# A joined projection stage in two attention layers, and the order of heads in the expert block's self attention

**Profile.** One profiled execution on the slowest core, in us unless ns is written; L12 is line 12 of the kernel. 1 busy time (PEld: TensorE's weight loads), 2 busy tenths in 40 slices (PEclk: granted clock), 3 DMA queues, 4 the chain that ended last, 5 costly groups with the idle time before them and its releaser, 6 DMA issues. The chain is left out here.

```text
span 2404.1 us, 44599 instructions
## 1 busy us (share of the span) xinstructions
PE 2066.4 (86%) x17629; PEld 1438.3 (60%) x17629; DVE 1358.7 (57%) x3398; ACT 1327.5 (55%) x2088; POOL 100.6 (4%) x335
## 2 busy tenths in 40 slices
PE   5499999945844799799999999999994559999997
PEld 3377777723632467577777777777772326666663
DVE  4588888865442521555555545545545556666662
ACT  3499999931312733355555555555552326676763
POOL 1000000000011200000000000000000310000000
PEclk9699999976875989899999999999996669999997
DMA  6411111103232011000000000000000631111110
GB/s 216 168 58 53 53 56 54 46 14 114 80 102 89 4 36 35 36 1 1 1 1 1 1 1 1 2 1 1 1 1 10 228 117 60 52 59 54 58 37 13
DMA packets 50709, 115.32 MB, mean 48 GB/s; under 512 B 6476, under 2 KB 26732, under 8 KB 50508
## 3 DMA queue, kind: packets, MB, share of 16 engines
q1 hardware_dynamic: 44172, 82.25, 11.0%
q0 software_dynamic: 6336, 30.28, 3.6%
HBM read 81.71 MB, written 30.80 MB: 47 GB/s over the span
## 5 line engine op out<-in xcount | busy, mean ns | idle before, releaser
L2316 ACT ACTIVATE a_prT<-bank 128x512 f32<-128x512 f32 (+1 forms) x448 | 232.7, 565 | 328.0 <-PE bank L2225 327.8
L1488 DVE CUSTOM_DVE_ANT_0 a_attn_junk<-wide,a_mask 128x801 f32<-128x801 f32 (+1 forms) x256 | 247.0, 992 | 125.5 <-PE wide L1319 124.1
L1431 ACT ACTIVATE a_attn_prT<-bank 128x512 f32<-128x512 f32 (+1 forms) x448 | 237.2, 566 | 119.7 <-PE bank L1336 98.3
L2341 DVE CUSTOM_DVE_ANT_0 a_sc<-wide,a_zeros 128x1024 f32<-128x1024 f32 (+1 forms) x256 | 243.1, 988 | 91.8 <-PE wide L2211 91.8
L1777 DVE CUSTOM_DVE_ANT_0 a_attn_sc<-wide,a_mask 128x801 f32<-128x801 f32 (+1 forms) x256 | 252.9, 989 | 18.4 <-PE wide L1631 16.2
L1647 PE MATMUL bank<-ident,a_attn_sc 128*128 128x128 f32 x1664 | 244.9, 276 | 15.3 <-ACT a_attn_prT L1736 14.1
L1647 PEld LDWEIGHTS bank<-ident,a_attn_sc 128*128 128x128 f32 x1664 | 198.8, 141 | 62.6 <-issue 42.7
L2225 PE MATMUL bank<-ident,a_sc 128*128 128x128 f32 x1664 | 231.2, 277 | 1.5 <-ACT a_prT L2316 1.5
L2225 PEld LDWEIGHTS bank<-ident,a_sc 128*128 128x128 f32 x1664 | 185.4, 141 | 54.4 <-issue 28.1
L1742 ACT ACTIVATE a_attn_sc<-a_attn_sc,a_attn_nmx 128x1601 f32<-128x1601 f32 x128 | 209.6, 1638 | 8.5 <-DVE a_attn_nmx L1783 8.5
L2211 PE MATMUL wide<-a_kT,a_qT 64*128 64x512 f32 (+1 forms) x1024 | 211.0, 529 | 0.0
(11 more groups left out here) (432 smaller groups left out, 2800.7 us busy)
## 6 DMA issues: line engine op xcount, KB each, us to landing
a_ks<-a_k_parts SPq DMA_DIRECT2D x128, 225.1 KB
a_proj_ctxb<-in_ctxT SPq DMA_DIRECT2D x12, 832.0 KB, 5.1
a_k_parts<-a_proj_kp POOLq DMA_DIRECT2D x24, 416.0 KB, 5.7
a_v_rows<-a_proj_vb POOLq DMA_DIRECT2D x8, 936.0 KB, 8.4
a_vs<-a_v_rows SPq DMA_DIRECT2D x32, 234.0 KB
a_q_stack<-a_proj_qp POOLq DMA_DIRECT2D x18, 256.0 KB, 4.4
a_qx<-a_q_stack SPq DMA_DIRECT2D x128, 36.0 KB
ctxT<-in_ctxT SPq DMA_DIRECT2D x4, 832.0 KB, 12.7
```

Source lines behind the costliest of these rows:

```text
L1431: act.activation(prT[0:keys, u % PRT, kt:kt + m, :], bank_of(s, f"W{g}")[0:keys, 0:m * S].rearrange("p (t q) -> p t q", q=S), ACT.Exp).the ...
L1488: dve.tensor_tensor_reduce(junk[:, n % 2, 0:w], S_WIDE[n % 2][:, 0:w], mask(qt, at, w), 1.0, LOWEST, ALU.add, ALU.max, mx[:, p % 2, qt, e, ...
L2316: copy = lambda out, src: act.activation(out, src, ACT.Copy)
L2341: dve.tensor_tensor_reduce(sc[:, s % 2, h, at:at + w], S_WIDE[h][:, 0:w], zeros[:, 0:w], 1.0, LOWEST, ALU.add, ALU.max, mx[:, s % 2, h, p: ...
```

**Old kernel.**

- median of 3 runs: 2402.89 us (2401.49 to 2403.2)
- profiled execution, its own time: 2405.89 us
- span of its trace: 2404.1 us, granted TensorE clock 0.911 of full
- layer 1: first projection matmul / first score matmul: 18.98 us / 97.26 us
- layer 4: first projection matmul / first score matmul: 1882.54 us / 1960.68 us
- layer norm's last write of xnT, layer 1 / layer 4: begins at 12.52 us / 1869.79 us, 0.69 us long
- expert block: first and last score matmul: 731.9 us / 821.6 us
- stores of one projection stage in layer 1 or 4: 12 of 416.0 KB (keys), 4 of 936.0 KB (values), 9 of 256.0 KB (queries)
- one context batch: 832.0 KB
- DMA in the busiest fortieth of the span: 216 GB/s at a mean busy share of 0.6

**Reference program.**

```python
def masked_attention(x, ctx, mask):            # L0 and L3, 16 heads of 8
    q, k, v = split(ln(x) @ Wq.T + bq), split(ctx @ Wk.T + bk), split(ctx @ Wv.T + bv)
    s = einsum('bhqd,bhkd->bhqk', q, k) / sqrt(8)
    s = s + mask * -1e9                        # L0;  L3: where(mask == 0, -1e9, s)
    return merge(softmax(s) @ v) @ Wo.T + bo

def self_attention(x):                         # first half of the expert block of L1
    q, k, v = split(ln(x) @ w_qkv)
    return merge(softmax(q @ k.T / sqrt(8)) @ v) @ w_proj

x = x + masked_attention(ln(x), ctx, mask0); x = x + ffn0(ln(x))
x = x + wide_attention(ln(x), ctx)                       # one head of 128
y = ln(x); y = y + self_attention(y); x = x + y + experts(ln(y))
x = x + pair_attention(ln(x), ctx);    x = x + ffn2(ln(x))
x = x + masked_attention(ln(x), ctx, mask3); x = x + ffn3(ln(x))
```

**Change tried.** Layers 1 and 4 get one stage, `project_stage`, that works by key chunks of 416 columns: ScalarE writes the first part straight from PSUM and the second from the remainder, VectorE makes the remainder and evacuates values, GpSimd makes the third part, and SyncE issues the stores. The bias and the passes over the masks are steps of VectorE within it. The layer norm stage issues the loads of context (layer 1), masks and padding rows without waiting for them; layer 4 reads the resident context. The self attention keeps `split_project_stage` but takes its pairs in groups of four heads through all batches, and all four output projections come at the end.

```diff
--- before.py
+++ after.py
-def layernorm_stage(core, name, src, dst, dstT=None, affine=None, loads=()):
+def layernorm_stage(core, name, src, dst, dstT=None, affine=None, loads=(), ahead=()):
...
             for tile, dram in loads:
                 sp.dma_start(tile, dram).then_inc(loaded, 16)
                 n += 1
+            for tile, dram, sem in ahead:
+                sp.dma_start(tile, dram).then_inc(sem, 16)
             if n:
                 sp.wait_ge(loaded, 16 * n)
...
             dve.wait_ge(added, B)
-def masked_head_layer(core, name, acc, mask, maskT, qkv_w, qk_bias, v_bias, wot, bo, late_loads=()):
+def project_stage(core, name, w, bias, scale, src, src_in, ck, k_rows, q_rows, v_rows, row=None, mask_work=()):
     nc = core.nc
+    blocks = len(src)
+    cols = src[0].shape[1]
+    kts, n_ck = cols // P, cols // ck
+    groups = [(g, min(4, kts - g)) for g in range(0, kts, 4)]
+    ng = len(groups)
+    total = blocks * n_ck
...
+    K_BANK, V_BANK, Q_BANK = core.bank[0:3], core.bank[3:6], core.bank[6:8]
+    with ExitStack() as ctx:
...
+        @block.sync
+        def _(sp):
+            sp.wait_ge(qpart3, 2)
+            for j in range(3):
+                for i in range(3):
+                    sp.dma_start(q_rows(j, i), qp[:, j, :]).then_inc(q_stored, 16)
+            for i in range(blocks):
+                sp.wait_ge(v_evac, ng * (i + 1))
+                sp.wait_ge(ones_in, 1)
+                sp.dma_start(v_rows(i), vb[:, i % 2, :, :]).then_inc(v_stored[i], 16)
+                sp.wait_ge(part3, n_ck * (i + 1))
+                for rows, j in k_rows(i):
+                    sp.dma_start(rows, kp[:, i % 2, j, :]).then_inc(k_stored[i], 16)
+            sp.wait_ge(q_stored, 16 * 9)
+            for i in range(blocks):
+                sp.wait_ge(v_stored[i], 16)
+                sp.wait_ge(k_stored[i], 16 * len(k_rows(i)))
+
+        @block.tensor
+        def _(pe):
+            for c in range(2):
+                pe.matmul(Q_BANK[c][:, :], w[:, 0, :], half(core.xnT, c), start=True, stop=True).then_inc(q_ready, 1)
+            for i in range(blocks):
+                if src_in:
+                    pe.wait_ge(src_in[i], 16)
+                for c in range(n_ck):
+                    n = n_ck * i + c
+                    if n >= 3:
+                        pe.wait_ge(rested, n - 2)
+                    pe.matmul(K_BANK[n % 3][:, 0:ck], w[:, 1, :], src[i][:, c * ck:(c + 1) * ck],
+                              start=True, stop=True).then_inc(k_ready, 1)
+                    if c < ng:
+                        m = ng * i + c
+                        kt, size = groups[c]
+                        if m >= 3:
+                            pe.wait_ge(v_evac, m - 2)
+                        for j in range(size):
+                            ins = pe.matmul(V_BANK[m % 3][:, j * P:(j + 1) * P], src[i][:, (kt + j) * P:(kt + j + 1) * P],
+                                            w[:, 2, :], start=True, stop=True)
+                        ins.then_inc(v_ready, 1)
+                if row and i == 0:
+                    pe.wait_ge(spread, 1)
+                    pe.wait_ge(q_evac, 2)
+                    pe.matmul(Q_BANK[0][:, 0:D], bvb[:, :], row[1], start=True, stop=True).then_inc(blended, 1)
+
+        @block.scalar
+        def _(act):
+            def first_part(n):
+                i = n // n_ck
+                act.wait_ge(k_ready, n + 1)
+                if i >= 2 and n % n_ck == 0:
+                    act.wait_ge(k_stored[i - 2], 16 * len(k_rows(i - 2)))
+                act.activation(part(n, 0), K_BANK[n % 3][:, 0:ck], ACT.Identity, bias=bias[:, 1:2]).then_inc(part1, 1)
+
+            def second_part(n):
+                act.wait_ge(rested, n + 1)
+                act.activation(part(n, 1), left(n), ACT.Copy).then_inc(part2, 1)
+
+            for c in range(2):
+                act.wait_ge(q_evac, c + 1)
+                act.activation(half(qp[:, 0, :], c), half(qf, c), ACT.Copy).then_inc(qpart1, 1)
+            for n in range(total + 1):
+                if n < total:
+                    first_part(n)
+                if n == 1:
+                    for c in range(2):
+                        act.wait_ge(qrest, c + 1)
+                        act.activation(half(qp[:, 1, :], c), half(qf, c), ACT.Copy).then_inc(qpart2, 1)
+                if n >= 1:
+                    second_part(n - 1)
+
+        @block.gpsimd
+        def _(pool):
+            for c in range(2):
+                pool.wait_ge(qpart2, c + 1)
+                pool.tensor_tensor(half(qp[:, 2, :], c), half(qf, c), half(qp[:, 1, :], c), ALU.subtract).then_inc(qpart3, 1)
+            for n in range(total):
+                pool.wait_ge(part2, n + 1)
+                pool.tensor_tensor(part(n, 2), left(n), part(n, 1), ALU.subtract).then_inc(part3, 1)
+
+        @block.vector
+        def _(dve):
+            for c in range(2):
+                dve.wait_ge(q_ready, c + 1)
+                dve.tensor_scalar(half(qf, c), Q_BANK[c][:, :], bias[:, 0:1], scale, ALU.add, ALU.mult).then_inc(q_evac, 1)
+            dve.memset(vb[:, :, :, :].rearrange("p k h (t d) -> p (k h t) d", d=VCOLS)[:, :, 8:9], 1.0).then_inc(ones_in, 1)
+            if row:
+                dve.tensor_scalar(bvb[:, :], core.ones[:, :], row[0], None, ALU.mult).then_inc(spread, 1)
+            for c in range(2):
+                dve.wait_ge(qpart1, c + 1)
+                dve.wait_ge(q_evac, c + 1)
+                dve.tensor_tensor(half(qf, c), half(qf, c), half(qp[:, 0, :], c), ALU.subtract).then_inc(qrest, 1)
+            for i in range(blocks):
+                for c in range(n_ck):
+                    n = n_ck * i + c
+                    dve.wait_ge(part1, n + 1)
+                    if i >= 2:
+                        dve.wait_ge(part3, n - 2 * n_ck + 1)
+                    dve.scalar_tensor_tensor(left(n), K_BANK[n % 3][:, 0:ck], bias[:, 1:2], part(n, 0), ALU.add,
+                                             ALU.subtract).then_inc(rested, 1)
+                    if c < ng:
+                        m = ng * i + c
+                        kt, size = groups[c]
+                        dve.wait_ge(v_ready, m + 1)
+                        if i >= 2 and c == 0:
+                            dve.wait_ge(v_stored[i - 2], 16)
+                        if m < 1:
+                            dve.wait_ge(ones_in, 1)
+                        out = vb[:, i % 2, :, kt * VCOLS:(kt + size) * VCOLS].rearrange("p h (t d) -> p t h d", d=VCOLS)[:, :, :, 0:8]
+                        dve.tensor_copy(out, V_BANK[m % 3][:, 0:size * P].rearrange("p (t h d) -> p t h d", t=size, h=HEADS)).then_inc(v_evac, 1)
+                if row and i == 0:
+                    dve.wait_ge(blended, 1)
+                    dve.tensor_tensor(line[:, :], Q_BANK[0][:, 0:D], row[2], ALU.add).then_inc(row_in, 1)
+                    dve.wait_ge(row_in, 1)
+                    dve.tensor_tensor(row[3][:, :, :], row[3][:, :, :], line[:, :].unsqueeze(1).broadcast_to([P, TT, D]),
+                                      ALU.add).then_inc(row_in, 1)
+                if i < len(mask_work):
+                    for step in mask_work[i]:
+                        step(dve).then_inc(masked, 1)
...
+def masked_head_layer(core, name, ln, acc, replaced):
+
+
+    nc, inp = core.nc, core.inp
     k_parts = nc.dram_tensor(name + "_k_parts", (B, HEADS, 3, 8, SCP), BF16, kind="Internal").ap()
     q_stack = nc.dram_tensor(name + "_q_stack", (HEADS, 3, 3, 8, B * S), BF16, kind="Internal").ap()
     v_rows = nc.dram_tensor(name + "_v_rows", (B, P, HEADS, KT * VCOLS), F32, kind="Internal").ap()
-    STACK, RING, V_RING = 72, 6 if maskT else 4, 3
+    STACK, RING, V_RING, LAST_ROW = 72, 6 if replaced else 4, 3, MAX_ROW + 6
     half = (SC + 1) // 2
     with ExitStack() as ctx:
...
-        split_project_stage(core, name + "_proj", qkv_w, qk_bias, 8.0 ** -0.5, True, k_parts, q_stack, v_rows, clear, late_loads)
-        bias_stage(core, name + "_bias", acc, v_bias, wot, bo)
+        vs = sb("vs", [P, V_RING, 4, KT * VCOLS])
+        mask_in = core.sem(name + "_mask_in")
+        loads = [(w[:, :, :], inp[name + "_w"]), (wot[:, :], inp[name + "_wot"]), (cols[:, :], inp[name + "_cols"]),
+                 (bo[:, :], inp[name + "_bo"].partition_broadcast(P))]
+        with ExitStack() as inner:
+            if replaced:
+                seen = core.sb(inner, name + "_seen", [P, 2, SC], I32)
+                seenT = core.sb(inner, name + "_seenT", [P, KT, S], I32)
+                src_in = None
+                spans = k_words[STACK:LAST_ROW, :].rearrange("p (r e c) -> p r e c", e=2, c=half)
+                ahead = [(seen[:, :, :], inp["mask3"].rearrange("(t p) k -> p t k", p=P), mask_in),
+                         (seenT[:, :, :], inp["mask3T"].rearrange("(t p) q -> p t q", p=P), mask_in)]
+                ahead += [(spans[:, :, e, :], inp["a3_pad"][:, e, :].unsqueeze(1).broadcast_to([LAST_ROW - STACK, RING // 2, half]),
```

(104 more changed lines are left out.)

57 lines of the change are left out of this document (21 added, 36 removed).

**Predicted.** It took one SyncE queue's transfers to bound the new stages of layers 1 and 4, and load waits the expert block's first pairs. Savings of 21, 28 and 17 us, less 1 us, sum to 65 us: 2338 us, range 2316 to 2362.

**After the run.** Faster: a run takes 3.0% less time than it did.

The changed kernel takes 2329.49 us (median of 4 runs, 2327.34 to 2330.60) against 2402.45 us before: a ratio of 0.9695, 95% interval 0.9679 to 0.9712, or 73 us less. The profiled execution took 2328.94 us with a span of 2327.2 us, 76.9 us shorter than the span before.

| stretch of the trace | before, us | after, us | difference |
|---|---|---|---|
| start to the first key load of layer 1 | 90.9 | 62.6 | -28.3 |
| expert block, statistics of the norm before the self attention to those of the norm behind it | 684.2 to 837.1 | 655.5 to 788.0 | -20.4 |
| layer 4, table load of its norm to its first key load | 1863.1 to 1954.5 | 1814.1 to 1874.7 | -30.8 |
| layer 4, first to last score matmul | 378.3 | 381.0 | +2.7 |

What follows compares the result with a forecast made beforehand.

Steps and rivals of the forecast that it cites:

- The main mechanism: Layers 1 and 4: overlapping the chain of stages saves 21 and 28 us; expert block: fewer pairs wait for loads, 17 us.
- The rate of the transfers in layer 1: Projection stage of layer 1: an estimated 260 GB/s through one SyncE queue, lasting about 62 us from the first load.
- the step that two buffers hold the later batches back: Projection stages of layers 1 and 4: two buffers hold batches three and four back until stores land; no separate size given.
- about 16 MB through one queue: Layers 1 and 4: one SyncE queue carries some 16 MB in each stage, loads ahead of stores, about 62 us.
- attention's key loads from 70 us in layer 1 and 28 us less in layer 4: First key loads at 70 us in layer 1 and 1926 us in layer 4, 21 and 28 us less.
- Queries were to start right behind the norm: Layers 1 and 4: queries start right behind the layer norm, near 14 us and 1871 us.
- the seven steps from the second pair to the ninth: Expert block: only the first two pairs wait for loads, so seven steps take about 15.5 us, 17 us less.
- 1 us against the change for the output steps: Expert block: the output steps in the drain give back little of the gain, say 1 us.
- The sum: Whole kernel: savings in layers 1 and 4 and the expert block, less the output steps, come to 65 us.

**Why the prediction was right.**

The prediction said 2338 us within 2316 to 2362, and the time is 2329.49 us. The main mechanism held in each of the three places, layers 1 and 4 and the expert block. The rate of the transfers in layer 1 was taken too low, the step that two buffers hold the later batches back fell, and smaller effects were missed.

**What made the kernel faster.** In layers 1 and 4 the joined stage overlaps what had been a chain within each context batch. With the earlier stages put back in layer 4 alone, though the resident context and the loads ahead stayed, batches came 11.1 to 11.9 us apart again at a DMA share of 0.56 to 0.60, and the kernel took 2356.02 us, 26.5 us more. Nearly half of that lies behind the last key stores, where their landing, the mask pass (which had stood ahead of the projections before the change) and the bias followed one another; the finer chunks, the other engines and the missing stages were not tried one by one, and layer 1's earlier stages were not put back alone. In the expert block the order of heads is the whole gain: with the order alone put back the kernel took 2350.45 us, and the block 152.9 us, as before the change, against 132.5 us in the changed kernel.

**Layers 1 and 4: the rate was mis-sized.** The prediction saw that, once computing overlaps, about 16 MB through one queue set the end, and priced them at an estimated 260 GB/s: attention's key loads from 70 us in layer 1 and 28 us less in layer 4. The stage of layer 1 moved 310 GB/s, and 374 GB/s in the fullest stretch of its stores, and the key loads began at 62.6 us. So 28.3 us came back there and not 21 us; in three other traces with the same stage the key loads began at 63.3 to 65.6 us, which leaves 25 us or more. Layer 4's stage moved 270 GB/s, near the estimate, and gave 30.8 us and not 28 us. The trace before had a better source for the rate than the 216 GB/s of its busiest fortieth, a stretch of layer 4 in which loads of the context and stores ran together (the last three columns are the granted clock, the busy share of the DMA engines and their GB/s):

```profile
1900.00:1920.00 20.00, 15.70 (x67) 11.05 (x65) 9.78 (x22) 9.65 (x12) 4.32 (x8) 0.77 0.90 296
```

At 296 GB/s the 16.4 MB of layer 1's stage would take an estimated 55 us, and they took 53 us. That the transfers bound the new stage is borne out from three sides. With four buffers all batches were computed ten microseconds earlier, and the kernel took 2329.19 us, the same. With 2.36 MB more to store besides, it took 2333.9 us, 4.7 us longer by the medians, though the intervals overlap. And when the projections waited for the loads, the DMA engines stood still for 7 us and more, and the kernel took 2351.42 us, 21.9 us more. Whether the DMA engines or the one queue that SyncE issues on set the rate was not separated, as no run used a second queue. The Trainium skill's page "DMA: Bandwidth & Descriptors", section "Specifications", states a limit of about 358 GB/s for HBM per core and 435 GB/s for the fabric; this trace has 374 GB/s over 9 us and 398 GB/s over 9.5 us, above the first and below the second, so here the measured rates count. By the page's 358 GB/s, an estimate for the 16.4 MB of layer 1's stage would be 46 us, where it took 53 us.

**Layers 1 and 4: the buffers.** The prediction also had the two buffers hold batches three and four back until stores land. The waits are there, 9.43 and 4.35 us on ScalarE in layer 1, but they cost little: with four buffers they are gone, and the first key load came at 61.4 us, 1 to 4 us earlier than in the traces with two. The stores were only queued earlier, and the end of the transfers hardly moved.

**Layer 4: the start.** Queries were to start right behind the norm. In layer 1 they did, at 13.58 us; in layer 4 they came 3.1 us after xnT, the norm's transposed output, was done, because SyncE was still issuing the padding loads, 6.28 us for two of them, and the block ends only when every engine is through its own list. These loads took a median of 12.2 us to land, and from 1824 to 1834 us the DMA engines moved only 194 GB/s at a busy share of 0.85.

**The expert block.** The prediction put the seven steps from the second pair to the ninth at 15.5 us where they had taken 32.7 us, and they take 14.5 us: 18.2 us of the block's 20.4 us. It counted 1 us against the change for the output steps, which now all run at the end. Taken out of the stream of pairs they gained more: the pairs from the ninth to the last took 43.8 us and not 50.0 us, while the drain from the last score matmul to the next norm took 18.7 us, 3.2 us longer than before. With the old order and the output steps left at the end, the block was as long as before the change, so without the order nothing is gained in sum. TensorE's granted clock belongs to this gain: 0.50, or 1.2 GHz, while it waited for loads, and 1.00, or 2.4 GHz, from 726 us on once pairs followed one another; its part was not separated from that of the waits. The Trainium skill's page "TensorE: Matmul & The Clock Gate", section "What's actually happening", says that the throttled state is the default and that activity releases it; the rows agree.

**What the prediction did not see.** The matmuls of layer 4 that now read 102 rows of keys and queries and not 128 made its attention 2.7 us longer. With 128 rows again it took 377.8 us, against 378.3 us before and 381.0 us with 102.

The sum was 65 us; the traces show 76.8 us from these parts (28.3 + 20.4 + 30.8 - 2.7) and the medians 73 us. In layer 4 the joined stage and the early start cost 26.0 and 10.4 us when undone one at a time, together more than the 30.8 us gained. That would fit that both serve to fill the same transfers, which was not tested.

**What to carry to other kernels.**

Ask what a stage will be bound by once its chain is overlapped, and price that limit by the rate of a full stretch with the same mix of loads and stores, not by a mean over a slice in which the queue ran empty: here 296 GB/s would have given 55 us and 216 GB/s 76 us, both estimates, for a stage that took 53 us. The fullest stretch alone, 374 GB/s, would have given 44 us, too little. When transfers set the end, feed the queue as early as possible: starting 10.9 us later made layer 1's stage end 12.2 us later, while two more buffers were worth 1 to 4 us. When loads pace a loop, order the loop so that what has already arrived is used as often as possible before the next arrival is needed.

**What was not expected of the hardware.**

An attention whose score matmuls read 102 partitions was slower than with 128: 380.2 to 381.2 us in six traces, against 377.8 and 378.3 us in two. Over 1664 matmuls of the mask and score pair the changed kernel lost 2.7 to 3.2 us, some 2 ns for each, though the mean durations of single records hardly differ (274 and 273 ns). Why is open; only these two row counts were run.

In layer 1 one DMA queue alone kept all DMA engines busy from 30 to 39 us (share 1.02 at 374 GB/s), so in that stretch the single queue was no limit. The rate at a nearly full share was not one number: 398 GB/s at 0.95 while only loads ran, and 309 GB/s at 0.94 in a stretch of stores alone, in the kernel with four buffers.
